# Expert tiles whose gate runs one tile ahead of the output, with more weight buffers, and a slot list whose first product is made on ScalarE

**Profile.** The page is one execution under the profiler, slowest core; times in us unless marked ns, Lnnn a source line. Parts: engine busy times, 40 slices in busy tenths (PEclk is TensorE's granted clock), DMA queues, the critical chain, the costliest instruction groups (busy, mean ns, idle before and its releaser), DMA issues. The chain is left out here.

```text
span 1997.0 us, 28016 instructions
## 1 busy us (share of the span) xinstructions
PE 1593.1 (80%) x9314; PEld 1247.0 (62%) x9316; DVE 1119.0 (56%) x3119; ACT 740.0 (37%) x2060; POOL 390.2 (20%) x508
## 2 busy tenths in 40 slices
PE   2888978999699787748859898499999867888375
PEld 1777847777588455437648687277878655555232
DVE  4777746232476677641136654533333277888686
ACT  0222321111111699512213243134232136899243
POOL 3000012431531000123264000221000081010000
PEclk8999988999899899969969899699999989999688
DMA  4000021566110000138711000423222140000001
GB/s 126 1 0 0 0 89 47 156 208 187 53 32 11 1 2 2 57 91 253 210 56 33 1 1 15 159 74 114 88 73 69 33 133 9 1 2 2 0 0 42
DMA packets 72351, 121.45 MB, mean 61 GB/s; under 512 B 16800, under 2 KB 46624, under 8 KB 70176
## 3 DMA queue, kind: packets, MB, share of 16 engines
q1 hardware_dynamic: 39296, 64.25, 10.6%
q0 software_dynamic: 11712, 32.00, 5.8%
q10 hardware_dynamic: 21216, 23.60, 3.3%
HBM read 94.12 MB, written 25.69 MB: 60 GB/s over the span
## 5 line engine op out<-in xcount | busy, mean ns | idle before, releaser
L2674 PE MATMUL x_bank<-x_xT,x_wf 128*128 128x320 f32 x512 | 140.7, 436 | 1.4 <-ACT x_xT L2696 1.4
L2685 PE MATMUL x_bank<-x_wp,x_hT 128*128 128x256 f32 x640 | 140.3, 380 | 1.1 <-DVE x_hT L2737 1.1
L123 PE MATMUL x_bank<-x_w,x_hT 128*128 128x256 f32 x432 | 109.8, 397 | 30.7 <-ACT x_hT L1041 11.3
L2685 PEld LDWEIGHTS x_bank<-x_wp,x_hT 128*128 128x128 f32 x640 | 121.0, 190 | 19.0 <-DVE x_hT L2737 3.0
L2038 ACT ACTIVATE a_pr<-a_pr,a_negmax 128x256 f32<-128x256 f32 x256 | 127.1, 502 | 8.4 <-POOL a_negmax L1883 5.1
L115 PE MATMUL x_bank<-x_xT,x_w 128*128 128x256 f32 x552 | 128.7, 383 | 1.4 <-ACT x_xT L1022 1.4
L2674 PEld LDWEIGHTS x_bank<-x_xT,x_wf 128*128 128x128 f32 x512 | 98.1, 192 | 42.0 <-ACT x_xT L2696 1.8
L2711 ACT ACTIVATE x_r<-x_bank 128x320 f32<-128x320 f32 x128 | 55.9, 437 | 174.2 <-PE x_bank L2674 174.2
L115 PEld LDWEIGHTS x_bank<-x_xT,x_w 128*128 128x128 f32 x552 | 105.7, 192 | 16.9 <-ACT x_xT L1022 2.0
L2737 DVE TENSOR_TENSOR x_hT<-x_r 128x320 f32<-128x320 f32 x128 | 63.0, 492 | 94.7 <-ACT x_r L2711 94.7
L2450 ACT ACTIVATE a_pr<-a_pr,a_negmax 128x128 f32<-128x128 f32 (+1 forms) x256 | 113.4, 449 | 5.5 <-DVEq L2543 2.3
(11 more groups left out here) (598 smaller groups left out, 3609.9 us busy)
## 6 DMA issues: line engine op xcount, KB each, us to landing
x_w<-L_ffn_experts SPq DMA_DIRECT2D x23, 512.0 KB, 4.1
x_w<-L_ffn_experts SPq DMA_DIRECT2D x46, 256.0 KB, 3.4
slot_results<-x_y ACTq DMA_DIRECT2D x46, 256.0 KB, 4.5
x_wf<-L_ffn_c_fc SPq DMA_DIRECT2D x8, 1024.0 KB, 6.2
x_wp<-L_ffn_c_proj SPq DMA_DIRECT2D x8, 1024.0 KB, 4.8
x_w<-L_ffn_experts SPq DMA_DIRECT2D x23, 257.0 KB, 4.0
slot_results<-x_y ACTq DMA_DIRECT2D x8, 640.0 KB, 6.3
x_bo<-L_ffn_b_out SPq DMA_DIRECT2D x23, 128.0 KB, 3.4
```

The costliest lines, as they stand in the source:

```text
L123: last = pe.matmul(out, xT[:, c, t * P:(t + 1) * P], w[:, c, :], start=(c == 0), stop=(c == chunks - 1))
L2674: last = pe.matmul(p_g[n % GB], wf[p][:, c, f * P:(f + 1) * P], xT[p][:, c, half * HALF:(half + 1) * HALF], start=(c == 0), stop=(c == DC ...
L2685: last = pe.matmul(p_o[t % 2], hT[:, f, t * P:(t + 1) * P], wp[p][:, f, :], start=(f == 0), stop=(f == FC - 1))
```

**Old kernel.**

| what | value |
|---|---|
| median of 3 runs | 2000.69 us (1993.92 to 2001.75) |
| profiled execution, its own time | 1998.74 us |
| its span | 1997.0 us |
| granted TensorE clock, mean | 0.924 |
| TensorE matmul busy | 1593.1 us (80%) |
| VectorE busy | 1119.0 us (56%) |
| ScalarE busy | 740.0 us (37%) |
| gated expert tiles, roughly | 370 to 510 us of the span |
| plain expert tiles, roughly | 890 to 1000 us of the span |

**Reference program.**

```python
# layer 0: gated experts (and one shared expert for every token)
scores = sigmoid(xn @ gate_w.T); top 2 of 8 experts, weight = score
y[token] += (silu(w * xn @ w1[e].T) * (w * xn @ w3[e].T)) @ w2[e].T     # the kernel scales the gathered rows by w
# layer 1: plain experts
probs = softmax(xn @ router_w); top 2 of 8
y[token] += prob * (gelu(xn @ w_in[e] + b_in[e]) @ w_out[e] + b_out[e])
# layer 2: experts with a fixed capacity (640 slots each); only its router is touched
```

**Patch.** In both tile passes TensorE now takes turn(i+2), gate(i+1), output(i), with two `hT` and `sg` buffers; ScalarE and VectorE follow the same order. Weights get three buffers in the gated pass (beside the shared expert's) and four in the plain one. In every router the first of the products that make `in_tile` (`hit` times the partition's number) moves from VectorE to an activation on ScalarE with a scale per partition, and TensorE waits for it before the slot list.

```diff
+    def scalar_partition(self, a):
+        a.wait_ge(self.consts, 1)
+        a.wait_ge(self.hit_ready, 1)
+        a.activation(self.in_tile[:, :, 0, :], self.hit[:], ACT.Copy, scale=self.partition[:, 0:1]).then_inc(self.partition_ready, 1)
...
-        v.drain()
-        for i in range(self.NV):
+        v.drain().then_inc(self.hit_ready, 1)
+        for i in range(1, self.NV):
             v.tensor_tensor(self.in_tile[:, :, i, :], self.hit[:], self.parts[:, i, :].unsqueeze(2).broadcast_to(per_slot), ALU.mult)
...
+    NW = 3 if gated else 4
...
-        sg, hT = sb("sg", [P, DC, TILE]), sb("hT", [P, DC, TILE])
+        sg, hT = ([sb(f"{n}{p}", [P, DC, TILE]) for p in range(2)] for n in ("sg", "hT"))
...
-                    p = i % 2
+                    p = i % NW
...
-                    if i >= 2:
-                        sp.wait_ge(u_ready if gated else h_ready, i - 1)
+                    if i >= NW:
+                        sp.wait_ge(u_ready if gated else h_ready, i - NW + 1)
                     sp.dma_start(wbuf[p][:, 0:W2], matrices[:, 0:W2]).then_inc(w_in[p], 16)
...
-                turn_tile(0)
-                for i in range(N):
+                def gate_up(i):
...
-                    if i + 1 < N:
-                        turn_tile(i + 1)
+
+                def rows_out(i):
...
+                turn_tile(0)
+                turn_tile(1)
+                gate_up(0)
+                for i in range(N):
+                    if i + 2 < N:
+                        turn_tile(i + 2)
+                    if i + 1 < N:
+                        gate_up(i + 1)
+                    rows_out(i)
...
+                copy_turned(0)
+                copy_turned(1)
+                hidden(0)
+                for i in range(N):
+                    if i + 2 < N:
+                        copy_turned(i + 2)
                     if i + 1 < N:
-                        copy_turned(i + 1)
+                        hidden(i + 1)
                     if i >= 1:
                         store(i - 1)
...
-                    scale(0)
-                    scale(1)
+                    for i in range(3):
+                        scale(i)
+                    product(0)
                 for i in range(N):
                     p = i % 2
                     if gated:
...
+                        if i + 3 < N:
+                            scale(i + 3)
+                        if i + 1 < N:
+                            product(i + 1)
```

More of the change, by code:

```diff
@@ L551, in __init__ @@
         self.W_DMAS = 1 if bias is None else 2
+        self.partition = sb("partition", [P, 1])
+        self.hit_ready, self.partition_ready = sem("hit_ready"), sem("partition_ready")
     def sync(self, sp):
@@ L573, in gpsimd @@
         iota(self.tile_iota[:], [[1, self.NH]])
-        iota(self.parts[:, 0, :], [[0, KT]], up=1)
+        iota(self.partition[:], [[0, 1]], up=1)
         iota(self.parts[:, 1, :], [[0, K], [1, NT]])
@@ L629, in tensor_slots @@
         pe.wait_ge(self.tile_ready, 1)
+        pe.wait_ge(self.partition_ready, 1)
         per = KT // self.LO_CHUNKS
@@ L843, in tiled_experts @@
         sem = lambda n: signals(f"{name}_{n}")
-        wbuf = [sb(f"w{p}", [P, WCOLS]) for p in range(2 + gated)]
+        wbuf = [sb(f"w{p}", [P, WCOLS]) for p in range(NW + gated)]
         w1 = [w[:, 0:DC * D].rearrange("p (c n) -> p c n", c=DC) for w in wbuf]
@@ L847, in tiled_experts @@
         w2 = [w[:, W2:WCOLS].rearrange("p (c n) -> p c n", c=DC) for w in wbuf]
-        SHARED, SHARED_AT = 2, (0, 1, 2, 3, 6)
-        bo = [sb(f"bo{p}", [P, D]) for p in range(2)] if not gated else None
+        SHARED, SHARED_AT = NW, (0, 1, 2, 3, 6)
+        bo = [sb(f"bo{p}", [P, D]) for p in range(NW)] if not gated else None
         xin = [sb(f"xin{p}", [P, TB, D]) for p in range(NX)]
         xT = [sb(f"xT{p}", [P, DC, TILE]) for p in range(2)]
-        sg, hT = sb("sg", [P, DC, TILE]), sb("hT", [P, DC, TILE])
+        sg, hT = ([sb(f"{n}{p}", [P, DC, TILE]) for p in range(2)] for n in ("sg", "hT"))
         y = [sb(f"y{p}", [P, TB, D]) for p in range(2)]
@@ L866, in tiled_experts @@
         x_in = [sem(f"x_in{p}") for p in range(NX)]
-        w_in, w2_in = ([sem(f"{n}{p}") for p in range(2)] for n in ("w_in", "w2_in"))
+        w_in, w2_in = ([sem(f"{n}{p}") for p in range(NW)] for n in ("w_in", "w2_in"))
         stored = [sem(f"stored{p}") for p in range(2)]
@@ L881, in _ @@
                 for i in range(N):
-                    p = i % 2
+                    p = i % NW
                     e = sp.value_load(sh.tile_expert[0:1, i:i + 1], min_val=0, max_val=E - 1)
                     matrices = wts[ds(e, 1), :, :].rearrange("a p n -> (a p) n")
-                    if i >= 2:
-                        sp.wait_ge(u_ready if gated else h_ready, i - 1)
+                    if i >= NW:
+                        sp.wait_ge(u_ready if gated else h_ready, i - NW + 1)
                     sp.dma_start(wbuf[p][:, 0:W2], matrices[:, 0:W2]).then_inc(w_in[p], 16)
-                    if i >= 2:
-                        sp.wait_ge(o_ready, i - 1)
+                    if i >= NW:
+                        sp.wait_ge(o_ready, i - NW + 1)
                     sp.dma_start(wbuf[p][:, W2:WCOLS], matrices[:, W2:WCOLS]).then_inc(w2_in[p], 16)
                     if not gated:
-                        if i >= 2:
-                            sp.wait_ge(y_ready, i - 1)
+                        if i >= NW:
+                            sp.wait_ge(y_ready, i - NW + 1)
                         sp.dma_start(bo[p][:], b_out[ds(e, 1), :].rearrange("a n -> (a n)").partition_broadcast(P)
@@ L939, in shared_out @@
                     for t in range(ST):
-                        last = project_rows(pe, p_o[0][:, t, :], hT, w2[SHARED], t)
+                        last = project_rows(pe, p_o[0][:, t, :], hT[0], w2[SHARED], t)
                     last.then_inc(o_s, 1)
@@ L969, in turn_tile @@
                     turn(pe, p_t[i % 2], xin[i % NX], sh.ident[:]).then_inc(turned, 1)
-                turn_tile(0)
-                for i in range(N):
+                def gate_up(i):
                     p = i % 2
                     pe.wait_ge(xT_ready, i + 1)
-                    pe.wait_ge(w_in[p], 16 * (i // 2 + 1))
+                    pe.wait_ge(w_in[i % NW], 16 * (i // NW + 1))
                     if gated and i == 0:
@@ L980, in _ @@
                     for c in range(DC):
-                        last = project(pe, p_g[p][:, c, :], w1[p], xT[p], c * P)
+                        last = project(pe, p_g[p][:, c, :], w1[i % NW], xT[p], c * P)
                     last.then_inc(g_ready, 1)
@@ L984, in _ @@
                         for c in range(DC):
-                            last = project(pe, p_u[p][:, c, :], w3[p], xT[p], c * P)
+                            last = project(pe, p_u[p][:, c, :], w3[i % NW], xT[p], c * P)
                         last.then_inc(u_ready, 1)
-                    if i + 1 < N:
-                        turn_tile(i + 1)
+                def rows_out(i):
+                    p = i % 2
                     pe.wait_ge(h_ready, i + 1)
-                    pe.wait_ge(w2_in[p], 16 * W2_DMAS * (i // 2 + 1))
+                    pe.wait_ge(w2_in[i % NW], 16 * W2_DMAS * (i // NW + 1))
                     if gated and i == 0:
@@ L995, in _ @@
                     for t in range(TB):
-                        last = project_rows(pe, p_o[p][:, t, :], hT, w2[p], t)
+                        last = project_rows(pe, p_o[p][:, t, :], hT[p], w2[i % NW], t)
                     last.then_inc(o_ready, 1)
+                turn_tile(0)
[7 more added lines that the diff above has]
+                    rows_out(i)
             @block.scalar
@@ L1012, in _ @@
                             a.wait_ge(h_s, b)
-                        a.activation(sg[:], p_g[0], ACT.Silu).then_inc(sg_s, 1)
+                        a.activation(sg[0][:], p_g[0], ACT.Silu).then_inc(sg_s, 1)
                         if b >= 1:
                             shared_y(b - 1)
+                        if b == 3:
+                            router.scalar_partition(a)
                     shared_y(B - 1)
+                else:
+                    router.scalar_partition(a)
                 def copy_turned(i):
@@ L1027, in store, with hidden @@
                                 ).then_inc(stored[i % 2], 16)
-                copy_turned(0)
-                for i in range(N):
+                def hidden(i):
                     p = i % 2
@@ L1033, in _ @@
                     if gated:
-                        if i >= 1:
-                            a.wait_ge(h_ready, i)
-                        a.activation(sg[:], p_g[p], ACT.Silu).then_inc(sg_ready, 1)
-                    else:
-                        if i >= 1:
-                            a.wait_ge(o_ready, i)
+                        if i >= 2:
+                            a.wait_ge(h_ready, i - 1)
+                        a.activation(sg[p][:], p_g[p], ACT.Silu).then_inc(sg_ready, 1)
```

(24 more changed lines are left out.)

**Forecast.** TensorE was taken to set the pace of both expert passes. Waits 19.6 plus routers 4, less starts 4 and plain-pass transfers 4, gave about 16 us: from 2000.69 to 1985 us, range 1976 to 1995.

**Effect.** The kernel now needs 1.6% less time.

The changed kernel takes 1966.12 us (median of 4, 1964.42 to 1969.09) against 2000.26 us for the kernel before, a ratio of 0.9837 with a 95% interval of 0.9812 to 0.9862.

A forecast was written before the change was run, and what follows sets the result against it.

The forecast's parts named there:

- the waits: Output matmuls waiting for their tile's hidden rows, 8.8 us gated and 10.8 plain; nearly all 19.6 us should go.
- about 4 us of work between gate and output: Both passes: the next tile's gate gives about 4 us of TensorE work, covering a latency of half a microsecond.
- the further weight loads: Slower case: weight loads ahead of gathered rows delay starts 5 and 4 us, tile waits become transfer waits; about 2009 us.
- bandwidth: Plain pass: same bytes in a tenth less time would want a transfer share of about 1.03; 4 us given back.
- starts: Start of each pass: turning two tiles, so waiting for two gathers, before the first gate; 2 us lost per pass.
- routers: Three routers: one product moved from VectorE to ScalarE brings the slot list earlier; up to 4.9 us, counted as 4.

**Why the prediction was wrong.**

**The main cause of the 34 us is the order of TensorE's work.** With the gate of the next tile put between a tile's gate and its output, TensorE no longer stops between the first output and the last of either pass (busy for 119.28 of 119.30 us and 83.13 of 83.20). The gated pass took 16.9 us less (164.6 to 147.7) and the plain one 16.8 us less (118.2 to 101.4). With only the old order put back, everything else new, the kernel took 1997.02 us, 31 us more than the 1966.12 us of the whole change; its two passes were 35.7 us longer, and the latent attention 4.9 us shorter.

**The step that failed: taking the idle gaps as the price of the waits.** The forecast counted 8.8 us of waits in the gated pass and 10.8 in the plain one, 19.6 together, and the low end of its range was all the gains it had counted, with no cost. The mechanism was right, the size was not: the two passes became 33.7 us shorter. TensorE's idle time in them fell by 19.8 us, and the time it is shown busy with the same matmuls by another 13.9 us, some 12 of them the further price of 45 stops, which the forecast had at nothing. Per tile the gaps were 0.40 and 0.49 us, but the periods fell by 0.67 and 0.76 us. A gap is counted from the end of the last matmul, which is modelled, whereas groups that follow without a wait overlap by 0.16 us (a turn lasts 0.60 us and the next group starts after 0.44), and the group that begins from a standstill needs 0.1 us more. A stop put in at another place of the tile had the same surcharge: gaps of 0.84 and 0.93 us cost 1.10 and 1.19. Over the 22 periods of each pass, 0.67 and 0.76 make 14.7 and 16.7 us, or 31.4. Most of the rest lies at the ends of the passes: the first gated output had stood still for 0.76 us and the last outputs for 1.20 and 0.93, and these stops went too. The forecast's windows also left out four waits at the starts of the passes, 2.1 us. And it took about 4 us of work between gate and output to cover the latency; that is the gated pass's (3.9 us), the plain pass has 2.2, which was still enough.

The Trainium skill says in "TensorE: Matmul & The Clock Gate", Step-by-step: what each phase is for, that the drain of one matmul overlaps the fill of the next, so that a stream is cheaper than its single latencies. The traces here agree with an overlap of 0.16 us between groups, which a stop takes away.

**The transfers of the plain pass were no limit.** I gave back 4 us because a busy share of 0.93 of the DMA engines at 243 GB/s, scaled to the shorter period, came to 1.03. Measured, a window of the pass shows 305 GB/s at a share of 0.98, with no idle time of TensorE in it: bytes rose by a quarter and the share by a twentieth. In this pass the share was no scale on which bytes could be extrapolated, and the profile before showed it: its neighbouring windows had 254 GB/s at 0.83 and 258 at 0.88.

**The later start cost little.** I took 2 us per pass for turning two tiles before the first gate. In the plain pass the wait for gathered rows grew from 7.0 to 10.0 us, but most of that came back, as more of the work behind it ran at the higher clock: the first gate took 2.84 us in place of 3.78 and the first output 1.90 in place of 2.69 (granted clock 0.67 from 871 to 874 us and 1.00 from 874 to 878; before, 0.50 from 886 to 890 and 0.68 from 890 to 894). From the list of sources to the end of the first output the pass took 18.0 us in place of 15.4; a gate and a turn more were done by then, 2.2 us of work that came later before, so I estimate the loss from these starts at 0.5 us. The added wait is the one for the second tile's rows (2.9 us); that for the first went from 7.0 to 7.1, so the further weight loads ahead of them did not push the start back. In the gated pass the later start cost nothing, as TensorE is still on the shared expert when the rows come: its only wait for ScalarE's copy at that point fell from 0.7 to 0.3 us.

**The product on ScalarE was worth what was forecast, and then given back.** I counted 4 us. The three routers became 2.7, 1.6 and 0.9 us shorter, 5.2 together. But in the profiled execution the latent attention behind the first pass became 4.7 us longer: a copy of VectorE, which now meets GpSimd's memset of 6.94 us, takes 8.18 us in place of 0.29, and TensorE waits 8.3 us for it in place of 0.4. Before, the same memset met a later operation of VectorE (4.06 us in place of 0.17). With the product alone put back on VectorE, the routers lost 5.3 us, the copy took 0.29 us again, and the time was 1967.63 us, 1.5 us more, with overlapping intervals. So the product as a whole shows no gain clear of noise here; and the collision depends on when the memset starts, which the forecast did not look at.

**The buffers** were rightly given no gain of their own (with the old order put back the passes took 163.9 and 120.9 us, before 164.6 and 118.2), but the forecast did not see that the order depends on them: with two weight buffers in each pass the kernel took 2009.06 us in its one run, and its plain pass 132.0 us in place of 101.4.

Terms, forecast and measured: waits 19.6 and some 34; bandwidth -4 and 0; starts -4 and about 0; routers 4 and 5, with 4.7 given back in the latent attention, which was not foreseen. Another 2.1 us of the difference between the two profiled executions lie ahead of the first router, where they are chance, and the sparse attention was 1.7 us longer, which stays unexplained. The errors of the forecast went the same way: the waits were worth 14 us more than counted, and some 8 us of costs did not come.

**What to carry to other kernels.**

Size a stop of TensorE from start to start, against a place in the same trace where the same group follows without a wait; the idle gap that the profile shows was 0.26 to 0.27 us short of that price here, for gaps from 0.40 to 0.93 us. Where a program can be cut at the same instructions before and after, compare busy time as well as idle time for the same matmuls. To run the next tile's first product ahead of this tile's last one, double what lies between them and give the weights further buffers (here one more in the gated pass and two in the plain one); with the old two the wait moved from the hidden rows to the weights. And look into the stage behind a faster one, where work that starts at another time may meet another engine's work that it used to miss.

**What the runs showed of the hardware.**

Some operations of VectorE do not end before a long memset of GpSimd does. In the changed kernel VectorE's copy begins at 498.15 us and ends at 506.33, just behind GpSimd's memset of 6.94 us, which begins at 499.25 (start, length, group, from the timeline):

```profile
498.15 8.18 DVE L2559 COPY a_bvx<-a_bvc 128x256 f32<-128x256 f32 x1
498.89 0.43 POOL L2280 MEMSET a_mask<- 128x384 f32 x1
499.25 6.94 POOL L2281 MEMSET a_vz<- 128x8192 f32 x1
506.39 1.35 PEld L2329 LDWEIGHTS a_bank<-a_Wo,a_bvx 128*128 128x128 f32 x4 [8.47 <-DVE a_bvx L2559]
```

The Trainium skill has it in "SBUF — State Buffer", Who interferes with whom: a copy of VectorE can, in some of its modes, need the ports that it shares with GpSimd, and the one that comes second is blocked for the whole instruction. The trace agrees with a block; but by the recorded starts the copy came first here and yet was the one that waited. Starts and lengths on GpSimd are rough in this profile, and who held the ports is not shown. The same 8 us befell the copy in the run with two weight buffers (7.97 us, from 511.4 us, memset from 512.2). In the four other executions (the kernel before, the old order put back, the product put back, a stop added) the copy was over before the memset began and took 0.29 to 0.33 us; the memset then held up a small operation of VectorE that otherwise takes 0.17 us (4.06, 4.27, 4.18 and 3.23 us). In all six the held operation ended within 0.2 us after the memset. Not every operation of VectorE is held: in the kernel before, four SCALAR_TENSOR_TENSOR and two batch-norm operations that ran during the memset took 1.83 and 0.75 us together, as much as the same ones without a memset later. The latent attention took 334 us in the two executions of the first kind and 327 to 329 in the four of the second. That the memset is the cause is read from these traces; it was not tried by moving the memset.

With two weight buffers the longest stop of the plain pass also cost TensorE's clock: after 3.94 us of standing still the eight gate matmuls took 3.75 us, in place of 1.89. The granted clock was 0.50 while they ran, the lower of its two levels (1.2 of 2.4 GHz), and 0.83 over the window of 20 us, where windows of the changed kernel's pass have 1.00:

```profile
960.00:980.00 20.00, 14.09 (x59) 11.63 (x58) 2.07 (x3) 4.27 (x9) 3.79 (x4) 0.83 0.83 198
966.60:970.40 3.80, 3.79 (x9) 3.08 (x10) 0.00 (x0) 0.01 (x1) 0.00 (x0) 0.50 1.04 266
```
